# A two-layer recurrent kernel: some work moved between half steps, x by token loaded once

## What was changed

Three things. The tables move some fills to other half steps: one of layer 1's x products from half step 0 to 1 (16 to 17, counted over two rounds), half of ffn1's input product from 8 to 9, ScalarE's bias copies from 3 and 6 to 6 and 8, its s1 from 8 to 9, and relus and inner sums with them. x by token comes from the host in one layout, is loaded once in four DMAs, and GpSimd adds beta to two chunks a step in steps 4 to 11; before, each round loaded one chunk and added beta. In the set-up, two early products move to round 2 and all of them behind the other fills of their half step, two 128x512 subtractions move from GpSimd to VectorE, and some set-up steps of VectorE move by one.

```diff
-EARLY_AT = [(0, s) for s in (0, 1, 2, 3, 6, 7)] + [(1, s) for s in range(STEPS)]
+EARLY_AT = [(0, s) for s in (0, 1, 2, 3, 6, 7)] + [(1, s) for s in (1, 2, 3, 5, 6, 7)] + [(2, 0), (2, 1)]
-INNER_AT = [(12, 2), (13, 1), (14, 1), (14, 2), (15, 1), (16, 1), (16, 2), (20, 1)]
+INNER_AT = [(12, 2), (13, 1), (14, 1), (14, 2), (15, 1), (16, 1), (18, 1), (20, 1)]
-FIRST_X_AT, L0_X_AT = [8, 9, 10, 11], [10, 12]
-L1_X_AT = [14, 16, 18, 20]
+FIRST_X_AT, L0_X_AT = [9, 10, 11, 12], [10, 12]
+L1_X_AT = [14, 17, 18, 20]
-FFN1_END_AT, FFN1_IN_AT = 6, [8, 8]
+FFN1_END_AT, FFN1_IN_AT = 6, [8, 9]
-TANHS_AT, GELU_AT, S1_AT = (1, 0), (2, 1), (8, 1)
+TANHS_AT, GELU_AT, S1_AT = (1, 0), (2, 1), (9, 0)
-RELU_AT = [(9, 0), (10, 0), (11, 0), (12, 0), (14, 0), (15, 0), (16, 0), (18, 0)]
-BIAS0_AT, BIAS1_AT = [(3, 0), (6, 0)], [(4, 0), (5, 0)]
+RELU_AT = [(10, 0), (11, 0), (12, 0), (14, 0), (15, 0), (16, 0), (18, 0), (19, 0)]
+BIAS0_AT, BIAS1_AT = [(6, 0), (8, 1)], [(4, 0), (5, 0)]
-CLUSTER_AT, RSTD_AT, X_BETA_AT = (4, 0), (10, 1), (14, 1)
+CLUSTER_AT, RSTD_AT = (4, 0), (10, 1)
+X_BETA_FROM = 4
...
# SyncE: x by token; the table and the ffn1 weights come after it in the queue
-            sp.dma_start(x_tok[0][:, :], x_dram[0]).then_inc(x_loaded[0], 16)
...
             sp.dma_start(x_t[:, 7:10], io["x_turned"][:, 7:10]).then_inc(x_t_loaded[3], 16)
+            for n in range(4):
+                sp.dma_start(x_beta[:, 4 * n:4 * n + 4], io["x_tokens"][:, 4 * n:4 * n + 4]).then_inc(x_loaded[n], 16)
...
-                if r.k is not None or r.n < CHUNKS - 2:
-                    sp.wait_ge(x_beta_ready, r.count(1, 1))
-                    sp.dma_start(x_tok[p][:, :], x_dram[r.index(2)]).then_inc(x_loaded[p], 16)
...
# GpSimd
-                if r.first and (half, after) == (13, 1):
-                    pool.wait_ge(l1_scaled, 4)
-                    nc.gpsimd.tensor_tensor(wh[1][:, :], wh[1][:, :], whb[1][:, 0], ALU.subtract).then_inc(l1_rest, 1)
-                if r.n == 1 and (half, after) == (3, 1):
-                    pool.wait_ge(l1_scaled, 5)
-                    nc.gpsimd.tensor_tensor(whb[1][:, 2], wh[1][:, :], whb[1][:, 1], ALU.subtract).then_inc(l1_w_ready, 1)
...
-                if (half, after) == X_BETA_AT and r.real:
-                    if r.first:
+                step = r.n * STEPS + half // 2
+                if half % 2 == 1 and after == 1 and 0 <= step - X_BETA_FROM < CHUNKS // 2:
+                    if step == X_BETA_FROM:
                         pool.wait_ge(w_ffn0, 144)
-                    pool.wait_ge(x_loaded[p], r.pairs(16, 16))
-                    if r.k is not None or r.n >= 2:
-                        pool.wait_ge(x1_ready, r.count(1, -1))
-                    nc.gpsimd.tensor_tensor(x_beta[p][:, :], x_tok[p][:, :], beta[:, :], ALU.add).then_inc(x_beta_ready, 1)
+                    for n in range(2 * (step - X_BETA_FROM), 2 * (step - X_BETA_FROM) + 2):
+                        pool.wait_ge(x_loaded[n // 4], 16)
+                        nc.gpsimd.tensor_tensor(x_beta[:, n], x_beta[:, n], beta[:, :], ALU.add).then_inc(x_beta_ready, 1)
...
# TensorE: early_part(...) goes from the head of fill() to its end, and
-                if (r.n, half) == (2, 0):
+                if (r.n, half) == (2, 4):
                     pe.wait_ge(x_pre_ready, EARLY_UNITS)
                     open_bank(1, 1)
...
# VectorE, set_up(n): the set-up step n = 5 joins n = 3, and
+                if n == 5:
+                    dve.wait_ge(l1_scaled, 4)
+                    nc.vector.tensor_tensor(wh[1][:, :], wh[1][:, :], whb[1][:, 0], ALU.subtract).then_inc(l1_rest, 1)
...
+                if n == 16:
+                    dve.wait_ge(l1_scaled, 5)
+                    nc.vector.tensor_tensor(whb[1][:, 2], wh[1][:, :], whb[1][:, 1], ALU.subtract).then_inc(l1_w_ready, 1)
```

More of the change, by code:

```diff
@@ L202, in build @@
         minus_half = sb("minus_half", [128, 1])
-        x_tok = [sb(f"x_tok{p}", [TOK, D]) for p in range(2)]
+        x_beta = sb("x_beta", [TOK, CHUNKS, D])
         x_t = sb("x_t", [D, CHUNKS, TOK])
         x_pre = sb("x_pre", [D, CHUNKS - EARLY_FROM, EARLY_GATES, TOK])
-        x_beta = [sb(f"x_beta{p}", [TOK, D]) for p in range(2)]
         h_high = [[sb(f"h_high{l}_{p}", [D, TOK], F16) for p in range(2)] for l in range(2)]
@@ L270, in build @@
         w_bias0, w_bias, w_cond, w_table = sem("w_bias0"), sem("w_bias"), sem("w_cond"), sem("w_table")
-        x_loaded = [sem(f"x_loaded{p}") for p in range(2)]
+        x_loaded = [sem(f"x_loaded{n}") for n in range(4)]
         out_stored = [sem(f"out_stored{p}") for p in range(2)]
@@ L325, in build @@
         h0_parts = [top(h0[:, :]), top(h0_rest[:, :]), h0_low[:, :]]
-        x_dram = io["x"].rearrange("b (c t) d -> c t b d", t=STEPS)
         out_dram = out.rearrange("b (c t) d -> c t b d", t=STEPS)
@@ L372, in _ @@
             sp.dma_start(x_t[:, 13:], io["x_turned"][:, 13:]).then_inc(x_t_loaded[5], 16)
-            sp.dma_start(x_tok[1][:, :], x_dram[1]).then_inc(x_loaded[1], 16)
             for half in range(2):
@@ L525, in h_part @@
                 was = p if s else 1 - p
+                if l == 1 and c.first and s == 0:
+                    pe.wait_ge(l1_w_ready, 2)
                 if c.first and s == 0:
@@ L608, in fill @@
                 prepare = r.n < CHUNKS - 1
-                if half % 2 == 0 and (r.n, half // 2) in EARLY_AT:
-                    early_part(EARLY_AT.index((r.n, half // 2)))
-                if (r.n, half) == (2, 0):
+                if (r.n, half) == (2, 4):
                     pe.wait_ge(x_pre_ready, EARLY_UNITS)
@@ L634, in fill @@
                             if c.first:
-                                pe.wait_ge(l1_w_ready, 2)
+                                pe.wait_ge(l1_w_ready, 1)
                             pe.wait_ge(x1t_ready, c.count(1, 1))
@@ L683, in fill @@
                     pe.transpose(turn_ps, x1_tok[c0.quarter][:, :], ident[:, :]).then_inc(x1t_ps_ready, 1)
+                if half % 2 == 0 and (r.n, half // 2) in EARLY_AT:
+                    early_part(EARLY_AT.index((r.n, half // 2)))
             def last_in(t):
@@ L756, in prepare_lstm1 @@
                     nc.scalar.activation(wx[1][:, 0:3 * D], wx[1][:, 0:3 * D], ACT.Identity, scale=0.5).then_inc(l1_w_ready, 1)
-                if half == 15:
+                if half == 13:
                     act.wait_ge(l1_rest, 1)
@@ L962, in set_up @@
                     done(nc.vector.tensor_scalar(sig_a[:, :], sig_raw[:, :], -0.3, -1.0, ALU.is_lt, ALU.mult))
+                    nc.vector.memset(hidden2[:, GRID:GRID + 1], 1.0)
+                    nc.vector.memset(gelu[:, CH:CH + 1], 1.0)
+                    done(nc.vector.tensor_tensor(slopes[:, 0:KNOTS - 1], knots[:, 1:KNOTS], knots[:, 0:KNOTS - 1], ALU.subtract))
+                    ready()
+                    nc.vector.tensor_copy(bends[:, 0:1], slopes[:, 0:1])
+                    nc.vector.tensor_tensor(bends[:, 1:KNOTS - 1], slopes[:, 1:KNOTS - 1], slopes[:, 0:KNOTS - 2], ALU.subtract)
+                    nc.vector.tensor_scalar(score_w[:, SCORES:], score_w[:, SCORES:], 0.5 / H_SCALE, None, ALU.mult)
+                    done(nc.vector.tensor_scalar(scale2[:, :], scale2[:, :], 2.0, None, ALU.mult))
                 if n == 4:
@@ L1155, in spline_step @@
                     dve.wait_ge(rstd_ready, c.count(1, 1))
+                    dve.wait_ge(x_beta_ready, c.count(1, 1))
                     nc.vector.scalar_tensor_tensor(out=x1_tok[c.quarter][:, :], in0=centred[:, :], scalar=rstd[:, :],
-                                                   in1=x_beta[c.parity][:, :], op0=ALU.mult, op1=ALU.add).then_inc(x1_ready, 1)
+                                                   in1=x_beta[:, c.n], op0=ALU.mult, op1=ALU.add).then_inc(x1_ready, 1)
             def add_up(r, c2):
@@ L1237, in body @@
                         lstm_mix(l, c, step_)
-                    if r.k is None and r.n < 2 and l:
+                    if r.k is None and r.n < 3 and l:
                         set_up(STEPS * r.n + s)
@@ L1250, in _ @@
             run_rounds(dve, body)
-_INS = ['x', 'x_turned', 'cond_turned', 'bias_turned', 'signatures_turned', 'L0_cond_Wx', 'L0_cond_Wh', 'L0_ffn_knot_values',
+_INS = ['x_tokens', 'x_turned', 'cond_turned', 'bias_turned', 'signatures_turned', 'L0_cond_Wx', 'L0_cond_Wh', 'L0_ffn_knot_values',
         'L0_ffn_temperature', 'L0_ffn_compress_w1', 'L0_ffn_compress_b1', 'L0_ffn_compress_w2', 'L0_ffn_compress_b2',
@@ L1270 @@
     laid["x_turned"] = x.reshape(B, CHUNKS, STEPS, D).transpose(3, 1, 2, 0).reshape(D, CHUNKS, TOK)
+    laid["x_tokens"] = x.reshape(B, CHUNKS, STEPS, D).transpose(2, 0, 1, 3).reshape(TOK, CHUNKS, D)
     laid["cond_turned"] = _np.asarray(inputs["cond_1024"]).T
```

## The computation

```python
x = x + ffn0(lstm(x, cond, L0_Wx, L0_Wh, L0_b))
x = x + ffn1(lstm(x, cond, L1_Wx, L1_Wh, L1_b))

def step(carry, xw_t):                  # 128 steps, each needs the h before
    preact = xw_t + prev_h @ Wh         # xw = x @ Wx + b, beforehand
    i, f, o, g = ...                    # sigmoid, sigmoid, sigmoid, tanh
    next_c = f * prev_c + i * g
    next_h = o * tanh(next_c)

def ffn0(h):   # routes each token to 1 of 8 clusters, then to 1 of its 8 tiles
    ...        # gelu and tanh of two small products; the tile's spline gives mag
    y = h + mag * directions[tile] * scale
    return (y - mean) / sqrt(var + eps) * gamma + beta

def ffn1(h):
    s = h @ Win + bin
    return ((relu(s[..., None] * W1 + b1) * W2).sum(-1) + b2) @ Wout + bout
```

## Baseline

| | |
|---|---|
| time, median of 3 | 330.55 us |
| profiled execution, time / span | 330.32 / 328.5 us |
| busy TensorE / VectorE / ScalarE / GpSimd | 87% / 80% / 62% / 29% |
| granted TensorE clock | 1.00 to about 45 us, 0.50 from 50 us on |
| chain that ended last | VectorE 42%, TensorE 37%, ScalarE 13%, issue 5%, DMA 1% |
| moved by DMA | 5.62 MB, nearly all in the first 25 us |

### Its profile

How to read it: one execution, slowest core, us unless ns; L and a number is a source line. 1 busy time by engine, 2 the same in 40 slices (tenths; PEclk the granted TensorE clock), 3 DMA queues, 4 the chain that set the end, 5 groups by cost and what they waited for, 6 DMA issues and landing times.

```text
span 328.5 us, 14768 instructions
## 1 busy us (share of the span) xinstructions
PE 287.4 (87%) x5727; PEld 253.4 (77%) x5727; DVE 263.8 (80%) x1679; ACT 204.8 (62%) x855; POOL 96.2 (29%) x373
## 2 busy tenths in 40 slices
PE   5987879999999999999999999999999998867542
PEld 5564768888898989898989898989888887755431
DVE  3568668789898989888989888888989898875584
ACT  3554445576767766767767676767676767554440
POOL 2142223333322323232323232323233233221341
PEclk9999995555555555555555555555555555555555
DMA  4420000000000000000000000000000000000000
GB/s 133 121 74 17 2 10 3 10 4 12 2 21 2 19 5 18 3 21 3 8 15 2 18 3 21 3 18 4 19 3 22 10 3 12 3 9 2 10 2 17
DMA packets 9427, 5.62 MB, mean 17 GB/s; under 512 B 3466, under 2 KB 8845, under 8 KB 9357
## 3 DMA queue, kind: packets, MB, share of 16 engines
q1 hardware_dynamic: 9068, 4.41, 4.9%
q10 hardware_dynamic: 288, 0.27, 0.2%
HBM read 3.62 MB, written 1.05 MB: 14 GB/s over the span
## 4 chain that ended last, share of the span: by engine, by line
DVE 42%; PE 37%; ACT 13%; issue 5%; DMA 1%; POOL 0%; POOLq 0%; ACTq 0%; DVEq 0%
PE pre L543 23%; DVE mixed L1018 9%; DVE h_high L1031 8%; ACT cell_tanh L789 7%; DVE gates L1025 7%; PE pre L519 6%; ACT gates L785 4%; DVE inner L1122 4%; DVE h_now L1036 3%; PE ps_d L570 2%; PE ps_a L558 2%; PE ps_c L576 2%; DVE x_tok L1156 1%; PE pre L601 1%; DVE one_hot L1107 1%
## 5 line engine op out<-in xcount | busy, mean ns | idle before, releaser
L543 PEld LDWEIGHTS pre<-h_high,whb 128*128 128x128 bf16 x3048 | 113.1, 107 | 58.9 <-DVE h_high L1031 55.5
L543 PE MATMUL pre<-h_high,whb 128*128 128x16 f16 x3048 | 126.2, 176 | 30.1 <-DVE h_high L1031 25.1
L423 POOL TENSOR_TENSOR h_low<-h_now,h_high 128x16 f16<-128x16 f32 x256 | 58.9, 230 | 217.7 <-DVE h_now L1036 217.7
L543 PE MATMUL pre<-h_low,whb 128*128 128x16 f16 x2032 | 95.4, 176 | 0.0
L789 ACT ACTIVATE cell_tanh<-gates 128x16 f32<-128x16 f32 x256 | 55.3, 216 | 64.2 <-DVE gates L1025 54.8
L785 ACT ACTIVATE gates<-pre 128x64 f32<-128x64 f32 x256 | 56.6, 221 | 44.5 <-PE pre L543 39.9
L519 PE MATMUL pre<-x_t,wx 128*128 128x128 f32 x200 | 74.0, 478 | 1.7 <-ACT wx L740 1.4
L543 PEld LDWEIGHTS pre<-h_low,whb 128*128 128x128 bf16 x2032 | 74.2, 105 | 1.1
L1018 DVE SCALAR_TENSOR_TENSOR mixed<-gates 128x48 f32<-128x48 f32 x256 | 54.1, 211 | 24.8 <-ACT gates L785 23.5
L1031 DVE TENSOR_TENSOR h_high<-mixed,cell_tanh 128x16 f16<-128x16 f32 x256 | 44.8, 175 | 22.9 <-ACT cell_tanh L789 15.2
L797 ACT ACTIVATE relus<-s,kb,kw 128x128 f32<-128x128 f32 x120 | 57.8, 482 | 0.0
(11 more groups left out here) (165 smaller groups left out, 307.1 us busy)
## 6 DMA issues: line engine op xcount, KB each, us to landing
x_tok<-in_x SPq DMA_DIRECT2D x16, 64.0 KB
out_x<-o_tok SPq DMA_DIRECT2D x16, 64.0 KB
x_t<-in_x_turned SPq DMA_DIRECT2D x5, 192.0 KB, 3.3
wh<-in_L_cond_Wh SPq DMA_DIRECT2D x2, 256.0 KB, 2.9
wx<-in_L_cond_Wx ACTq DMA_DIRECT2D x1, 256.0 KB, 3.4
wx<-in_L_cond_Wx SPq DMA_DIRECT2D x1, 256.0 KB, 3.7
x_t<-in_x_turned SPq DMA_DIRECT2D x1, 64.0 KB, 3.1
beta<-in_L_ffn_norm_beta SPq DMA_DIRECT2D x1, 64.0 KB, 2.7
```

Of the source, the lines that this page charges most:

```text
L423: nc.gpsimd.tensor_tensor(h_low[l][p][:, now], h_now[l][:, :], h_high[l][p][:, now], ALU.subtract).then_inc(part_ready[l][1], 1)
L543: mm = pe.matmul(pre[l][p][:, q, s], whb[l][:, wp, g * D:(g + 1) * D], h_part_of(l, was, part, before), start=False, stop=True, skip_group ...
```

## Measured

The edit saved 1.2% of the run time.

The changed kernel takes 326.47 us (median of 4, 326.01 to 326.72), the one before 330.40 us in the same comparison: a ratio of 0.9879, 95% interval 0.9862 to 0.9896. The profiled execution has a span of 324.5 us, 4.0 us less.

The account below looks back on a forecast made before the run. The prediction took the order of TensorE's work, with fills pushing the other layer's step behind them, as the bound. From 330.55 us it took 4 us for 13 rounds and 0.5 for the set-up: 326.0 us, between 322.0 and 330.0.

Parts of the forecast that it names:

- a steady saving of 0.3 us in each of 13 rounds: Steady rounds: x product move, ffn1 h_low move and x_beta add together, 4 us over 13 rounds.
- The x product moved from half step 0 to 1 gains 0.2 to 0.3 us a round: Round's head: 0.55 us of x moves behind layer 1's step into slack before its next; 0.2 to 0.3 us gained.
- Half of the ffn1 product moved from 8 to 9 gains at most 0.1 us: Half step 8 gives up its last two h_low matmuls in the same way, for 0.1 us at most.
- The x + beta add costs less than 0.1 us a round: Steady rounds: without GpSimd's 0.46 us add, VectorE's cell update takes 0.17 us, not 0.34; under 0.1 us gained.
- The set-up gains 0.5 us: Set-up: VectorE's 1.22 us table copy, beside GpSimd's subtraction, gains about 1 us; subtraction on VectorE gives back 0.5.
- The way to the other side: 1 MB of x queued before table and FFN weights; first routing waits some 5 us: 333 us; slower 0.16.
- The two early x products in round 2: Set-up: two early x products move to round 2 and cost about nothing there.

## Looking back

### Why the prediction was right on the time and wrong on its sources

The prediction said 326.0 us (322 to 330), faster; 326.47 us was measured. It rested on a steady saving of 0.3 us in each of 13 rounds and on 0.5 us from the set-up. The usual round became 0.35 us shorter, and the set-up lost 0.85 us. That the time came out so near was luck: terms that were wrong in opposite directions cancelled.

**The main cause.** A round of 16 half steps went from 17.18 to 16.83 us, by two things of about the same size. Moving two ffn1 matmuls from half step 8 to 9, with ScalarE's and VectorE's work that follows them, is worth 0.18 us a round: by itself it brought the kernel from 330.25 to 327.85 us. The rest, 0.17 us, needs two edits together: x + beta no longer added by GpSimd in every round, and layer 1's x product moved from half step 0 to 1. Taking either one back out of the changed kernel gave 17.00 us (the add back, 327.21 us) and 16.96 us (the product back, 328.08 us) a round.

A third edit has a part in it that the prediction doesn't name, ScalarE's bias copies at half steps 6 and 8 in place of 3 and 6. With the ffn1 matmuls and the x product moved in the kernel before and the copies left where they were, a round took 17.09 us (329.02 us); the changed kernel with the add back took 17.00 us. In a steady round these two differ in the places of the copies and in how x by token is loaded. The trace shows 0.08 us of it in half step 3, where ScalarE's tanh of the cell stood behind a copy and a relu; the move of the copies was not run by itself.

**"The x product moved from half step 0 to 1 gains 0.2 to 0.3 us a round": this step failed.** Alone it gave nothing (330.71 against 330.25 us, round 17.20 against 17.18). The prediction saw that layer 1's step would start sooner, and it does, by 0.25 us. It took the slack behind the step as free, and it is not. Between layer 1's step and its next one, TensorE has the matmuls of both layers and two fills, and that stretch already held an x product and only 0.24 us of idle time. With the second product, of 0.55 us, the next step came 2.33 us after the last and not 1.95, and half steps 1 to 7 took 7.59 us for 7.30. In front of its step TensorE now waited 0.27 us for layer 1's h_high, a wait that the product had filled.

So the move costs 0.3 us in half steps 1 to 7, in the kernel before and in the changed one alike (7.29 to 7.59 us there). What it wins in half steps 15 and 0 is 0.25 us beside the add of beta and 0.43 us without it (2.42 to 1.99 us). Only the second is more than the cost.

**"Half of the ffn1 product moved from 8 to 9 gains at most 0.1 us": mis-sized.** It measured 0.18 us a round, about 2.4 us in all. There the receiving stretch had room: TensorE idled 0.30 us before layer 1's step 11, and the two matmuls take 0.21 us. Layer 1's loop of 1.95 us was unchanged and began 0.21 us sooner. The figures stood in the trace of before; the prediction argued this move by analogy with the other one and didn't read that wait.

**"The x + beta add costs less than 0.1 us a round": right mechanism, wrong size.** The prediction took VectorE's cell update at 0.34 us beside the add and 0.17 us without it, and put part of this 0.17 us on the loop. All of it is on the loop once the x product is out of the way (17.00 against 16.83 us a round with the add put back). With the x product still in front of layer 1's step, half steps 15 and 0 take 2.41 us with the add and 2.42 without: TensorE comes to the step late anyway. Which of two delays counts depends on the other: the larger hides the smaller, and only without both does the step start sooner.

The Trainium skill, "SBUF — State Buffer", section "Who interferes with whom", says that a VectorE instruction with two SBUF inputs and a GpSimd instruction that reads SBUF block each other for the whole instruction, the one that starts first winning. This case agrees on who waits: in the kernel with the add back, the cell update started 0.14 us after the add (194.75 and 194.61), and ended at 195.08, 0.02 us behind it. By these records it did not run its whole 0.17 us after the add's end.

**"The set-up gains 0.5 us": wrong in sign.** What the prediction counted came only in part. The table copy that had taken 1.22 us beside GpSimd's 128x512 subtraction took 0.52 us, but the copy before it went from 0.20 to 0.46 us and the subtraction behind it from 0.35 to 0.52 us, as GpSimd's adds of beta now run there (27.21 and 29.95). The three together went from 1.77 to 1.50 us. Three things that it didn't count weigh more.

- The bias copy of ScalarE that opens the next chunk's PSUM bank moved from half step 6 to 8. In round 0 TensorE's first x product waits for it and starts at 17.21 us, and layer 0's step behind it comes 0.62 us late. With ScalarE's bias copies and the x products of round 0 alone put back, the kernel takes 325.62 us, and round 3 begins 0.62 us sooner.
- The 16 adds of beta, two a step, run beside VectorE's set-up work. With them back in the rounds, round 3 began 1.2 us sooner; so of the 2.2 us that leaving the add out of 13 rounds wins (0.17 each), 1.2 us were paid in the set-up.
- VectorE's first subtraction, now at 20.00 to 20.68, blocks GpSimd in turn. Timeline of the changed kernel:

```profile
20.00 0.68 DVE L972 TENSOR_TENSOR wh<-wh,whb 128x512 f32<-128x512 f32 x1
...
20.16 0.60 POOL L418 TENSOR_TENSOR h_low<-h_now,h_high 128x16 f16<-128x16 f32 x1 [0.65 <-DVE h_now L1032]
...
20.82 0.38 PE L534 MATMUL pre<-h_low,whb 128*128 128x16 f16 x8 [0.27 <-POOL h_low L418]
```

The low part of h takes 0.60 us where it has 0.21 us elsewhere, and ends at 20.76; TensorE waits for it. The other subtraction, at 45.01 to 45.70, does the same to the low part at 45.17, 0.60 us again, which stands on the chain too. This was read from the trace and not run by itself.

**The way to the other side**, x by token in the queue ahead of the table so that routing waits for 5 us: no such wait shows. VectorE's first work on the table follows in the chain directly on its own h_now, at 26.96 us. Of the 5.62 MB not nearly all but about half, 2.7 MB, moved in the first 25 us of the kernel before; in the changed kernel it is 3.6 MB.

**The two early x products in round 2 "cost about nothing"**: not run by itself. Round 2 loses 0.24 us (0.61 to 0.85 us behind), but so it does in the kernel with the ffn1 matmuls alone moved, which leaves the early products where they were (0.09 us ahead to 0.15 us behind).

The sum, by the marks: +0.85 us to the start of round 3, -4.2 us in rounds 3 to 15, -0.24 us in the last recurrent steps, and -0.4 us behind them, which weren't followed up: -4.0 us, the difference of the two spans. The prediction's total was near because a set-up that was off by 1.35 us (0.85 lost, 0.5 expected as gain) stood against 0.2 us more from the rounds (4.2 and not 4 us) and 0.64 us at the end that it didn't count.

### To carry to other kernels

Where two recurrences share one in-order engine, look at each stretch between two steps of one layer: a fill that moves out of one stretch enters the next. Set what the first wins against what the second loses, which is the fill's length less the time that the engine idles there: 0.21 us of matmuls into 0.30 us of idle time cost 0.03 us, 0.55 us into 0.24 us cost 0.3 us. Before moving a fill out from in front of a step, check what else that step waits for; two delays that overlap have to go together. Work gathered from the rounds into the set-up is paid there at the set-up's prices: look at what it runs beside.

### What the runs showed of the hardware

- A short instruction waits out a long one between VectorE and GpSimd, in both directions: GpSimd's 128x16 subtraction took 0.60 us beside VectorE's 128x512 one of 0.68 us, and VectorE's 64x193 copy took 1.22 us beside GpSimd's 128x512 subtraction of 1.15 us.
- The record of the granted clock was no guide here. In the profiled execution of the kernel with both moves it stands at 1.00 throughout, in all the others at 0.50 (the lower level, 1.2 GHz) from about 55 us on. Yet the recurrent matmuls have a mean of 177 ns and the x products of 485 ns in the former, 177 and 482 ns in the changed kernel, and four executions of the kernel with both moves, recorded with mean clocks of 1.00, 0.57, 0.57 and 0.52, took 328.96 to 329.07 us.
- The x products do have a faster pace, for a few microseconds only. In the kernel before, a pair of them took 0.47 us at 47.02, just before the granted clock fell from 1.00 to 0.50, and 0.77 us at 53.19. In the kernel with both moves the pairs from 43.87 on took 0.76 us and more under a recorded clock of 1.00, so there TensorE ran as the others did at 0.50. And in the changed kernel a pair at 17.21 took 0.80 us, also at a recorded 1.00.
